# Splitting a gating multiply, its transposes and its PSUM copy into two halves, the first placed inside the loop over heads

## The edit

The multiply and the transposes are done by halves of 1024 columns (two heads each). The first half (multiply, 8 transposes, copy into `vog[:, 0:1024]`) is planned right after the state update of head 1, and so ahead of head 2 in the order of every engine; the second half stays behind the loop. The resources `gsil` and `on_` are split into `_a` and `_b`. The definition of `ogtr` moves up, unchanged.

```diff
-                   reads=[ores, "rh"], writes=["on_"])
+                   reads=[ores, "rh"], writes=["on_a" if h < 2 else "on_b"])
...
                 st(DVE, s_ev, reads=["PA0", "PA1", "gv"], writes=[f"S{h}"])
 
-            st(DVE, lambda e: e.tensor_tensor(gsil[:, :], gsil[:, :], on_[:, :], ALU.mult),
-               reads=["gsil", "on_"], writes=["gsil"])
...
-            st(PE, (lambda e: ogtr(e, 0)), reads=["gsil", "idbf"], writes=["T0"])
-            st(ACT, lambda e: e.activation(vog[:, 0:1024], T0[:, :], AF.Copy), reads=["T0"], writes=["vog_a"])
-            st(PE, (lambda e: ogtr(e, 1)), reads=["gsil", "idbf"], writes=["T1"])
+                if h == 1:
+                    st(DVE, lambda e: e.tensor_tensor(gsil[:, 0:1024], gsil[:, 0:1024],
+                                                      on_[:, 0:1024], ALU.mult),
+                       reads=["gsil_a", "on_a"], writes=["gsil_a"])
+                    st(PE, (lambda e: ogtr(e, 0)), reads=["gsil_a", "idbf"], writes=["T0"])
+                    st(ACT, lambda e: e.activation(vog[:, 0:1024], T0[:, :], AF.Copy),
+                       reads=["T0"], writes=["vog_a"])
+
+            st(DVE, lambda e: e.tensor_tensor(gsil[:, 1024:2048], gsil[:, 1024:2048],
+                                              on_[:, 1024:2048], ALU.mult),
+               reads=["gsil_b", "on_b"], writes=["gsil_b"])
+
+            st(PE, (lambda e: ogtr(e, 1)), reads=["gsil_b", "idbf"], writes=["T1"])
             st(ACT, lambda e: e.activation(vog[:, 1024:2048], T1[:, :], AF.Copy), reads=["T1"], writes=["vog_b"])
```

More of the change, by code:

```diff
@@ L280, in xptr @@
                     return i
-                st(PE, xptr, reads=["gsil", "idbf"], writes=["T0"])
+                st(PE, xptr, reads=["gsil_a", "idbf"], writes=["T0"])
                 st(ACT, (lambda e, t=t: e.activation(xpfm[:, t * 1024:(t + 1) * 1024], T0[:, :], AF.Copy)),
@@ L461, in build_nc @@
             st(ACT, lambda e: e.activation(gsil[:, 0:1024], PBp[:, :], AF.Silu),
-               reads=["PB0", "PB1"], writes=["gsil"])
+               reads=["PB0", "PB1"], writes=["gsil_a"])
             st(PE, (lambda e: g_mm(e, 2, PAp)), reads=["xfm", "W2"], writes=["PA0", "PA1"])
             st(ACT, lambda e: e.activation(gsil[:, 1024:2048], PAp[:, :], AF.Silu),
-               reads=["PA0", "PA1"], writes=["gsil"])
+               reads=["PA0", "PA1"], writes=["gsil_b"])
             def at_pair(h):
@@ L476, in at_pair, with ogtr @@
                    reads=["PC", "maskbf"], writes=["At0"])
+            def ogtr(e, half):
+                tb = Tb[half]
+                for c in range(8):
+                    i = e.transpose(tb[:, c * 128:(c + 1) * 128],
+                                    gsil[:, half * 1024 + c * 128:half * 1024 + (c + 1) * 128], idbf[:, :])
+                return i
             at_pair(0)
@@ L585, in build_nc @@
                                               ALU.add, ALU.mult),
-               reads=["r_", "stt"], writes=["gsil"])
+               reads=["r_", "stt"], writes=["gsil_a"])
             if DEBUG and t == 0:
```

## What the kernel has to compute

```python
o = _chunk_simple_gla(q, k, v, gk)            # state S carried from chunk to chunk
g = (x @ Wg).reshape(B, N, NH, DV)            # NH = 4, DV = 512
on = o * jax.lax.rsqrt(jnp.mean(o * o, axis=-1, keepdims=True) + EPS) * gnorm_w
o = on * (g * jax.nn.sigmoid(g))
o = o.reshape(B, N, NH * DV)
return o @ Wo                                  # then layernorm(x + ...)
```

## The kernel as it stood

| | |
|---|---|
| time, runs | 2399.04 us median of 3 (2324.56 to 2598.88) |
| the profiled execution's own time | 2324.56 us |
| its span, slowest core | 2322.9 us (cores 2304.5 to 2322.9) |
| PE busy (TensorE matmul) | 1865.0 us, 80% of the span |
| DVE busy (VectorE) | 618.3 us, 27% |
| ACT busy (ScalarE) | 627.5 us, 27% |
| granted TensorE clock, per core | 0.868 to 0.878 |
| chain that ended last | PE 75%, ACT 8%, DVE 7%, issue 4% |
| one attention tile | about 61.8 us (multiply of one tile at 601.94 us, of the next at 663.77 us) |

### Its profile

One profiled execution on the slowest core, in us unless ns is written; L12 is line 12 of the kernel. 1 busy time (PEld: TensorE's weight loads), 2 busy tenths in 40 slices (PEclk: granted clock), 3 DMA queues, 4 the chain that ended last, 5 costly groups with the idle time before them and its releaser, 6 DMA issues.

```text
span 2322.9 us, 24291 instructions; the slowest of 8 cores (2304.5 to 2322.9 us)
## 1 busy us (share of the span) xinstructions
PE 1865.0 (80%) x9360; PEld 821.3 (35%) x9360; DVE 618.3 (27%) x1316; ACT 627.5 (27%) x1107; POOL 19.1 (1%) x30
## 2 busy tenths in 40 slices
PE   2077778777767777777899999999999999999941
PEld 1033333333333333333344444444444444444420
DVE  0033443243333333444222111111111111111134
ACT  0023332223332333332222222222222222222244
POOL 1000000000000000000000000000000000000000
PEclk8577877677777777788999999999999999999965
DMA  9900000000000000002603012040210404000012
GB/s 162 149 7 4 10 10 10 9 10 10 10 10 10 10 1 10 10 9 38 109 1 65 9 26 48 1 73 1 40 34 2 72 1 73 1 1 1 1 46 99
DMA packets 18449, 68.91 MB, mean 30 GB/s; under 512 B 1664, under 2 KB 1952, under 8 KB 18336
## 3 DMA queue, kind: packets, MB, share of 16 engines
q0 software_dynamic: 13008, 50.39, 12.9%
q1 hardware_dynamic: 5328, 16.98, 2.2%
HBM read 109.37 MB, written 8.39 MB: 51 GB/s over the span
## 4 chain that ended last, share of the span: by engine, by line
PE 75%; ACT 8%; DVE 7%; another core or an unknown queue 4%; issue 4%; ACTq 1%; DVEq 0%; DMA 0%; SPq 0%
PE PC L671 10%; PE PD L673 10%; PE PA L628 5%; PE PA L630 5%; PE PB L628 5%; PE PB L630 5%; PE PC L546 3%; PE PD L547 3%; PE T L655 3%; PE PA L429 2%; PE PA L431 2%; PE PC L675 2%; DVE S L519 1%; PE PA L457 1%
## 5 line engine op out<-in xcount | busy, mean ns | idle before, releaser
L671 PE MATMUL PC<-W,k 128*128 128x512 bf16 x1024 | 390.5, 381 | 2.8 <-ACT k L658 2.8
L673 PE MATMUL PD<-W,k 128*128 128x512 bf16 x1024 | 389.1, 380 | 0.0
L682 DVE SCALAR_TENSOR_TENSOR W<-PC,csb,W 128x512 bf16<-128x512 f32 x128 | 96.1, 750 | 910.5 <-PE PD L677 910.5
L658 ACT ACTIVATE k<-T 128x1024 bf16<-128x1024 bf16 x128 | 131.1, 1024 | 453.8 <-PE T L655 453.8
L628 PE MATMUL PA<-W,xpfm 128*128 128x512 bf16 x512 | 195.1, 381 | 0.1
L630 PE MATMUL PA<-W,xpfm 128*128 128x512 bf16 x512 | 195.1, 381 | 0.0
L628 PE MATMUL PB<-W,xpfm 128*128 128x512 bf16 x512 | 194.1, 379 | 0.0
L630 PE MATMUL PB<-W,xpfm 128*128 128x512 bf16 x512 | 194.0, 379 | 0.0
L671 PEld LDWEIGHTS PC<-W,k 128*128 128x128 bf16 x1024 | 100.2, 98 | 162.9 <-issue 57.6
L673 PEld LDWEIGHTS PD<-W,k 128*128 128x128 bf16 x1024 | 100.5, 98 | 106.3 <-issue 1.1
L546 PE MATMUL PC<-W,vog 128*128 128x512 bf16 x256 | 117.8, 460 | 0.4 <-ACT vog L534 0.4
(11 more groups left out here) (188 smaller groups left out, 2516.0 us busy)
## 6 DMA issues: line engine op xcount, KB each, us to landing
W<-win POOLq DMA_DIRECT2D x8, 2048.0 KB, 15.9
W<-wout POOLq DMA_DIRECT2D x8, 2048.0 KB, 15.6
xf<-x SPq DMA_DIRECT2D x16, 512.0 KB, 3.8
out<-xf SPq DMA_DIRECT2D x16, 512.0 KB, 2.6
W<-wv POOLq DMA_DIRECT2D x1, 4096.0 KB, 56.5
W<-wg POOLq DMA_DIRECT2D x1, 4096.0 KB, 80.8
W<-wo POOLq DMA_DIRECT2D x1, 4096.0 KB, 104.2
W<-wq POOLq DMA_DIRECT2D x1, 2048.0 KB, 20.7
```

The source lines that it names most:

```text
L658: st(ACT, (lambda e, tp=tp: e.activation(k1[:, :], Tb[tp][:, :], AF.Copy)), reads=[f"T{tp}"], writes=["k1", "k1a", "k1b"])
L671: e.matmul(PCp[:, :], hc, W1[:, base + 8192 + c * 1024:base + 8192 + c * 1024 + 512], start=(c == 0), stop=False)
L673: e.matmul(PDp[:, :], hc, W1[:, base + 8192 + c * 1024 + 512:base + 8192 + (c + 1) * 1024], start=(c == 0), stop=False)
L682: e.scalar_tensor_tensor(W3[:, t * 1024:t * 1024 + 512], PCp[:, :], csb[:, t * 8 + e_i:t * 8 + e_i + 1], W3[:, t * 1024:t * 1024 + 512], A ...
```

## On the chip

The edit cost 2.4% of the run time.

| | before | changed |
|---|---|---|
| time, median (lowest to highest) | 2375.70 us (2324.07 to 2611.45), 14 executions | 2403.18 us (2374.57 to 2683.36), 13 executions |
| ratio to before | | 1.0239, 95% interval 1.0178 to 1.0301 |
| the profiled execution's own time | 2324.56 us | 2374.96 us |
| spans by core | 2304.5 to 2322.9 us | 2354.8 to 2373.2 us |

The shortest core grew by 50.3 us, the longest by 50.3 us, the profiled execution by 50.4 us: 3.1 us for each of 16 tiles.

What follows compares the result with a forecast made beforehand. No engine was taken as full; one chain of handovers through the loop over heads and what follows bounds each tile. Cost 4.5 us less gain 1.5 us, over 16 tiles, put 47 us on 2324.56 us: 2372 us, range 2350 to 2400 us.

Steps and rivals of the forecast that it cites:

- Head 2's output product waits for state update, half multiply, transposes and copy, and head 3's scaled output comes 4.4 to 4.7 us later: Cost in the loop over heads: head 2's product would start at about 909.3 us instead of 904.63 us, in each tile.
- Behind the loop 1.5 us a tile are won: Gain behind the loop: half multiply about 0.6 us less, one copy fewer before the cast of x 0.92 us less.
- The sum, 3.0 us a tile and 47 us in all, 2372 us: Whole kernel: 4.5 us cost less 1.5 us gain a tile, 16 tiles, on top of 2324.56 us; 2.0% more.
- TensorE might hold the full clock through the moved work, for 2350 us: Rival: moved transposes and products of heads 2 and 3 shrink, about 1.5 us a tile lost; within 2%, chance 0.45.
- The time is counted from the one profiled execution of 2324.56 us, with 2350 to 2400 us as the range: Base of the forecast: 47 us added to the profiled execution's 2324.56 us; slower by over 2% had chance 0.53.
- two large pieces: The sum's terms per tile: 4.5 us lost through head 2's wait in the loop, 1.5 us won behind the loop.

## Afterwards

### Why the prediction was right in its cause and wrong in its range

**The main cause.** The kernel became 2.4% slower (1.8 to 3.0%), for the most part because the eight transposes of the first half, planned ahead of head 2, make TensorE, which runs its matmuls in order, stand still until head 1's state update and the half multiply are done. With only the transposes and the copy taken out of the loop, and the multiply left in it, the kernel took 2299.37 us beside 2307.85 us for the kernel before on that chip; with the transposes left in and only the copy taken out it took 2356.80 to 2357.96 us beside 2310.05 to 2312.63 us. With the multiply done in halves but all of it behind the loop the kernel took 2303.33 and 2304.80 us beside 2307.85 us, so the split by itself costs nothing. The copy ahead of head 2 accounts for 4 to 5 us.

- *Head 2's output product waits for state update, half multiply, transposes and copy, and head 3's scaled output comes 4.4 to 4.7 us later.* Right, a little high in size. Over 14 tiles the distance from head 1's to head 3's scaled output grew from 6.19 to 10.54 us, by 4.35 us. In one tile head 2's product came 4.85 us later (forecast 4.7), and head 3's followed it after 2.30 us (forecast 2.5 to 2.8). In the changed kernel's trace TensorE idles 2.41 us ahead of the transposes and 1.26 us ahead of the product. The Trainium skill, "PSUM — Partial Sum Buffer", section "Engine vs sequencer instructions", says that matmuls start and complete in program order. A trace agrees: where the products name their own half of v as read, head 2's product has every operand ready and nothing else to wait for, and still it started only at 858.50 us, behind the transposes at 857.70 us, which had waited 2.26 us for the multiply.
- *Behind the loop 1.5 us a tile are won.* Right: 6.30 us became 4.84 us, 1.46 us less. The half multiply took 0.68 us instead of 1.22 us, 0.54 us less where the forecast had 0.6.
- *The sum, 3.0 us a tile and 47 us in all, 2372 us.* It was 3.15 us a tile (and 16 times 3.0 us is 48 us, not 47); the profiled execution went from 2324.56 to 2374.96 us, 50.4 us. The sum lacked 0.27 us a tile in the products that follow, where TensorE's clock was lower: the 32 matmuls of one product with Wo took 8.88 us at a granted clock of 0.79 in the kernel before and 9.20 us at 0.77 in the changed one.
- *TensorE might hold the full clock through the moved work, for 2350 us.* It did not: the eight moved transposes took 1.01 us, as the eight behind the loop did.
- *The time is counted from the one profiled execution of 2324.56 us, with 2350 to 2400 us as the range.* This is the step that failed. The median of the 13 executions was 2403.18 us, 3 us above the range. Six of the 13 lie at 2374.57 to 2379.83 us, where the sum had put them. In the one of 2403.18 us six cores span 2353.9 to 2357.3 us, and two span 2400.3 and 2400.9 us at a granted clock of 0.85, where the six have 0.88. The three times at hand already showed such a spread, from 2324.56 to 2598.88 us with a median of 2399.04 us, and all 14 executions of the kernel before have a median of 2375.70 us. The upper end left 1.2% above the sum for it. The difference between the kernels was sized well, the level from which it was counted was not. That the median came so near the range is chance as well: counted from the median at hand, the same sum gives 2446 us.

**What the size of a tile hid.** The sum adds and subtracts pieces of the chain as though each arrived at the end. Its two large pieces were right, but that their difference arrived nearly whole was in part luck. Where a piece was taken away alone, much of it did not arrive. With the false wait for the copy removed (each product names only its own half of v as read), the loop was 1.17 us shorter and the tile as long as in the changed kernel (64.81 against 64.84 us). The same way of summing gives that kernel 1.9 us a tile over the kernel before; it had 3.1 us. With the multiply alone in the loop, 1.46 us were won behind it, 0.21 us lost in it, and the tile was 61.42 us, where the kernel before had 61.69 us. Each time the products after it ran longer at 1.2 GHz: one Wo product took 9.96 us at a granted clock of 0.71 instead of 9.20 us at 0.77, and 9.74 us at 0.72 with the multiply alone in the loop instead of 8.88 us at 0.79 in the kernel before. The Trainium skill, "TensorE: Matmul & The Clock Gate", section "What's actually happening", says that a monitor sets the clock by how busy the array has been, over a window that is free-running and does not reset when a kernel starts. The traces agree in so far as an earlier start of the Wo product did not bring an equally earlier return to 2.4 GHz. Its first matmul at the full clock (0.38 us) came 3.8 us after its start in the kernel before and 5.5 us after it with the multiply alone in the loop, 4.5 us in the changed kernel and 5.9 us without its false wait. Why the return came when it did was not tested.

### What to carry to other kernels

Before a piece of work is moved forward, look at the order of every engine that it touches: on VectorE the multiply fell into idle time and cost little, on TensorE its transposes stood ahead of work that was ready, and stopped it. Here the best order was to multiply early and to plan the dependent transposes behind the products that do not need them; it brought 0.4%. Forecast the difference between two kernels and the level of the time apart: when a few executions of the same kernel already lie 2324.56 to 2598.88 us apart, the range has to hold that spread around the sum.

### What the runs showed of the hardware

- Time won in a chain of handovers can be lost again at TensorE's lower clock. From head 1's scaled output to the cast of x it took 12.49 us in the kernel before, 11.91 us with both halves behind the loop and 11.24 us with the multiply alone in the loop, and the tiles took 61.69, 61.44 and 61.42 us. In the changed kernel and in the one whose products name their own half of v it took 15.38 and 14.39 us, and the tiles 64.84 and 64.81 us. So the chain differs by up to 1.25 us inside each group, the mean tile by 0.27 us at most, and no mean of the table lies between 61.7 and 64.8 us. That these are fixed steps, and that the clock makes them, was not tested.
- A lower mean granted clock need not mean a longer time: the changed kernel, run again on a second chip, had 0.88 on every core and spans of 2355.9 to 2359.8 us; the kernel without the false wait, with about 1 us less of waiting a tile, had 0.86 and 2349.0 to 2352.4 us.
